# Splitting 392 edge chunks into 256 counted ones in 68 groups and 136 gathered ones, with two buffers for the count blocks

### What does this kernel compute?

```python
def prop(h):
    return jax.ops.segment_sum(w[:, None] * h[row], col, num_segments=n)   # w = -dis[row] * (row != col) * dis[col]
tx0 = x
out = tx0 @ weight[0]
tx1 = prop(x)
out = out + tx1 @ weight[1]
for k in range(2, weight.shape[0]):          # weight.shape[0] == 4
    tx2 = 2.0 * prop(tx1) - tx0
    out = out + tx2 @ weight[k]
    tx0, tx1 = (tx1, tx2)
return out + bias
```

### What does the change do?

Six groups of three chunks fewer and seventeen groups of two more give 256 counted chunks in 68 groups; 136 chunks are left to gather, in 17 steps of 8 chunks and 4 groups. The count blocks pass through two buffers of SBUF in place of three, block g being loaded when block g - 2 has been multiplied. In the second layer's pass the keys are counted 8 chunks a step in 32 steps, in place of 5 a step in 48, through eight key windows in place of five, and ScalarE issues the load of a step's types before it counts and not after.

```diff
-    GROUP_SIZES = ((17, 1), (13, 1), (11, 1), (9, 1), (8, 1), (7, 2), (6, 3), (5, 5), (4, 9), (3, 23), (2, 10))
+    GROUP_SIZES = ((17, 1), (13, 1), (11, 1), (9, 1), (8, 1), (7, 2), (6, 3), (5, 5), (4, 9), (3, 17), (2, 27))
...
-    assert DSTEPS * CPS == NCH - DC and GPS * DSTEPS == G == 57
+    assert DSTEPS * CPS == NCH - DC and GPS * DSTEPS == G == 68 and GPS == 4
...
-                    KR = 5
+                    KR = 8
...
-                            def step_of(s, first):
+                            def step_of(s, first, counted=False):
                                 if not first:
                                     act.wait_ge(hot, s + 1)
                                 act.dma_start(types[:, :], A["type_line"][:, bass.ds(s * (BPS * P), BPS * P)]
                                               .broadcast_to([NZ, BPS * P])).then_inc(types_loaded, 16)
+                                if counted:
+                                    for k in range(KR):
+                                        count_same(s - 1, k)
...
-                            with act.Fori(1, STEPS) as s:
+                            with act.Fori(1, DC // KR + 1) as s:
+                                step_of(s, False, True)
+                            with act.Fori(DC // KR + 1, STEPS) as s:
                                 step_of(s, False)
-                                for k in range(KR):
-                                    count_same(s - 1, k)
...
-            AFTER = {2: 0, 4: 1, 7: 2}
-            BLOCK_BEFORE = {1: 0, 4: 1, 6: 2}
-            TURN_BEFORE = {3: 0, 5: 1}
+            CR = 2
+            AFTER = {2: 0, 4: 1, 6: 2, 7: 3}
+            BLOCK_BEFORE = {1: 0, 3: 1, 5: 2, 7: 3}
+            TURN_BEFORE = {3: 0, 5: 1, 7: 2}
...
-                counts = [sb(ctx, f"counts{k}", [P, USED], u8) for k in range(GPS)]
+                counts = [sb(ctx, f"counts{k}", [P, USED], u8) for k in range(CR)]
...
-                                for g, half in (((0, 0), (0, 1), (1, 0)), ((1, 1), (2, 0), (2, 1)))[h]:
+                                for g, half in (((0, 0), (0, 1), (1, 0), (1, 1)), ((2, 0), (2, 1), (3, 0), (3, 1)))[h]:
                                     at = slice(half * HALF, (half + 1) * HALF)
                                     sp.wait_ge(counts_used, n * (2 * GPS) + g * 2 + half + 1)
                                     sp.sem_inc(load_turn, 1)
-                                    sp.dma_start(counts[g][:, at].unsqueeze(1),
+                                    sp.dma_start(counts[g % CR][:, at].unsqueeze(1),
                                                  cells_of[bass.ds(n * GPS + g, 1), :, at].rearrange("a p z -> p a z")
-                                                 ).then_inc(counts_loaded[g][half], 16)
+                                                 ).then_inc(counts_loaded[g % CR][half], 16)
...
-                        pe.sem_inc(counts_used, 2 * GPS)
-
-                        pe.sem_inc(block_taken, 1)
-                        pe.sem_inc(block_turn, 1)
+                        pe.sem_inc(counts_used, 2 * CR)
+
+                        pe.sem_inc(block_taken, 2)
+                        pe.sem_inc(block_turn, 2)
...
-                            if g != 1:
-                                pe.wait_ge(block_taken, n * GPS + (g if g == 0 else g - 1) + 1)
+                            pe.wait_ge(block_taken, n * GPS + g + 1)
                             for half in range(2):
-                                pe.wait_ge(counts_loaded[g][half], n * 16 + 16)
+                                pe.wait_ge(counts_loaded[g % CR][half], n * 32 + (g // CR) * 16 + 16)
                                 pe.sem_inc(product_turn, 1)
                                 for b in range(half * NB // 2, (half + 1) * NB // 2):
                                     mm = pe.matmul(block_sum[g % 2][:, 0:3 * F],
-                                                   counts[g][:, b * P:(b + 1) * P].bitcast(f8),
+                                                   counts[g % CR][:, b * P:(b + 1) * P].bitcast(f8),
                                                    parts[:, b, :, :].rearrange("p k f -> p (k f)"),
                                                    start=(b == 0), stop=(b == NB - 1))
                                 mm.then_inc(counts_used, 1)
```

More of the change, by code:

```diff
@@ L81, in gnn_program @@
     cells_of = cells.rearrange("(g p r) a -> g p (r a)", p=P, r=P * P)
-    key_line = dram("key_line", [REACH + DC * 512 + 8 * (USED // 28)])
+    key_line = dram("key_line", [REACH + DC * 512 + 16 * (USED // 28)])
     guard_dram = dram("guard_dram", [1, P])
@@ L381, in edge_pass @@
                     at += 8 * WINDOW // 2
-                    parity_int = scratch[:, at:at + DC].bitcast(i32)
-                    parity = scratch[:, at + DC:at + 2 * DC]
+                    parity_int = key_window[0][:, 0:DC].bitcast(i32)
+                    parity = key_window[1][:, 0:DC]
                     guard_col = sb(ctx, "guard_col", [P, 1])
@@ L739, in _ @@
                                           ).then_inc(keys_stored, 16)
-                            act.dma_start(key_line[REACH + DC * 512:REACH + DC * 512 + 8 * (USED // 28)]
-                                          .rearrange("(a b) -> a b", a=8), zero_cells_row[0:8, :]
+                            act.dma_start(key_line[REACH + DC * 512:REACH + DC * 512 + 16 * (USED // 28)]
+                                          .rearrange("(a b) -> a b", a=16), zero_cells_row[0:16, :]
                                           ).then_inc(keys_stored, 16)
@@ L761, in _ @@
                             for k in range(KR):
-                                act.wait_ge(key_window_loaded[k], STEPS * 16)
+                                act.wait_ge(key_window_loaded[k], (DC // KR + 1) * 16)
                     if l0:
@@ L1019, in dense_pass @@
                 index_loaded = [sem(ctx, f"index_loaded{h}") for h in range(2)]
-                counts_loaded = [[sem(ctx, f"counts_loaded{k}_{half}") for half in range(2)] for k in range(GPS)]
+                counts_loaded = [[sem(ctx, f"counts_loaded{k}_{half}") for half in range(2)] for k in range(CR)]
                 counts_used = sem(ctx, "counts_used")
@@ L1100, in turn_of @@
                         def turn_of(n, g):
[L1101 to L1105, removed]
+                            pe.wait_ge(block_taken, n * GPS + g + 3)
+                            if g >= 2:
+                                pe.wait_ge(added, n * AS + AS + place["group", g - 2])
+                            else:
+                                pe.wait_ge(added, n * AS + place["group", g + 2])
                             for k in range(3):
@@ L1118, in _ @@
                                 chunk_of(n, c)
-                            turn_of(n, 2)
+                            turn_of(n, 3)
                     @block.scalar
@@ L1130, in _ @@
                             for g in range(GPS):
-                                act.wait_ge(counts_used, n * (2 * GPS) + g * 2 + 2 + 2 * GPS)
-                                if g != 1:
-                                    act.wait_ge(block_turn, n * GPS + (g if g == 0 else g - 1) + 1)
+                                act.wait_ge(counts_used, n * (2 * GPS) + g * 2 + 2 + 2 * CR)
+                                act.wait_ge(block_turn, n * GPS + g + 1)
                                 act.activation(block_rows[g % 2][:, :], block_sum[g % 2][:, 0:3 * F],
@@ L1156, in add_group @@
                         def add_group(n, g, base):
-                            dve.wait_ge(block_turn, n * GPS + g + 2)
+                            dve.wait_ge(block_turn, n * GPS + g + 3)
                             dve.wait_ge(added, n * AS + AS + place["group", g] - 1)
@@ L1180, in _ @@
                             add_chunk(n, CPS - 1, base_of(n, CPS - 1))
-                            add_group(n, 2, group_base_of(n, 2))
+                            add_group(n, 3, group_base_of(n, 3))
             clear_used()
```

### What did one profiled run look like?

How to read it: one execution, slowest core, us unless ns; L and a number is a source line. 1 busy time by engine, 2 the same in 40 slices (tenths; PEclk the granted TensorE clock), 3 DMA queues, 4 the chain that set the end, 5 groups by cost and what they waited for, 6 DMA issues and landing times. The chain is left out here.

```text
span 11589.5 us, 202068 instructions
## 1 busy us (share of the span) xinstructions
PE 5869.2 (51%) x47058; PEld 4839.9 (42%) x47058; DVE 5329.5 (46%) x22698; ACT 2279.7 (20%) x7270; POOL 8338.2 (72%) x7621
## 2 busy tenths in 40 slices
PE   3444444743333333676137777777754444444441
PEld 2333333532222223566137767767743333333331
DVE  6666666555555555777112222232253333333335
ACT  1111111424445445100000020020032222222221
POOL 6777777256666665677777757757758888888886
PEclk9999999955555555777569878988955555555555
DMA  3222223253333333566124434434445555555554
GB/s 101 79 79 79 79 79 79 104 88 84 87 85 87 85 87 73 150 166 172 30 71 142 137 114 142 139 113 138 128 107 95 103 101 96 103 97 99 103 95 109
DMA packets 1070096, 1188.56 MB, mean 103 GB/s; under 512 B 625432, under 2 KB 891230, under 8 KB 1044446
## 3 DMA queue, kind: packets, MB, share of 16 engines
q1 hardware_dynamic: 561744, 951.16, 25.1%
q0 software_dynamic: 415232, 165.05, 13.8%
q10 hardware_dynamic: 93040, 71.51, 2.5%
HBM read 991.93 MB, written 195.09 MB: 102 GB/s over the span
## 5 line engine op out<-in xcount | busy, mean ns | idle before, releaser
L472 POOL DMA_INDIRECT gathered_p<-table_l,index_p x3136 | 3057.4, 975 | 1174.8 <-issue 927.8
L1989 POOL DMA_INDIRECT sum<-summed_p,row_index_p x1568 | 2465.8, 1573 | 525.1 <-issue 464.1
L512 PE MATMUL chunk_sum_p<-onehot_p,gathered_p 128*48 128x128 f32 x6272 | 1509.3, 422 | 1910.9 <-DVE onehot_p L645 1387.7
L1062 POOL DMA_INDIRECT gathered_p<-table_l,index_p x1824 | 1743.9, 956 | 714.4 <-issue 545.8
L512 PEld LDWEIGHTS chunk_sum_p<-onehot_p,gathered_p 128*48 128x48 f32 x6272 | 1139.2, 196 | 2209.6 <-DVE onehot_p L645 1335.3
L1094 PE MATMUL block_sum_p<-parts_p,counts_p 128*128 128x144 bf16 x16758 | 1172.0, 236 | 0.0
L1094 PEld LDWEIGHTS block_sum_p<-parts_p,counts_p 128*128 128x128 fp8e4 x16758 | 1140.4, 103 | 42.1 <-issue 42.1
L855 POOL DMA_INDIRECT cells<-count_p,cell_index_p x960 | 941.8, 981 | 299.6 <-issue 219.0
L1083 PE MATMUL chunk_sum_p<-onehot_p,gathered_p 128*48 128x128 f32 x3648 | 521.8, 295 | 927.9 <-DMA gathered_p<-table_l,index_p 874.9
L2010 PE MATMUL hid_ps_p<-attr_t_p,filter_w_p 80*96 80x256 f32 x784 | 452.1, 680 | 904.5 <-DMA attr_t_p<-in_ea_t 904.5
L1153 DVE TENSOR_TENSOR accT_p<-accT_p,chunk_sum_p 48x128 f32 x456 | 127.5, 280 | 1578.9 <-PE chunk_sum_p L1083 1526.5
(11 more groups left out here) (248 smaller groups left out, 9873.1 us busy)
## 6 DMA issues: line engine op xcount, KB each, us to landing
counts_p<-cells SPq DMA_DIRECT2D x342, 784.0 KB, 5.8
line_p<-in_src_lines SPq DMA_DIRECT2D x392, 256.0 KB
line_p<-in_dst_lines SPq DMA_DIRECT2D x392, 256.0 KB
dst_b_p<-in_dst_lines SPq DMA_DIRECT2D x98, 1024.0 KB
src_b_p<-in_src_lines SPq DMA_DIRECT2D x98, 1024.0 KB, 7.9
cells<-zero_cells_row_p SPq DMA_DIRECT2D x57, 1568.0 KB
gathered_p<-table_l,index_p POOLq DMA_INDIRECT x4960, 2.4
attr_p<-in_attr SPq DMA_DIRECT2D x98, 384.0 KB, 3.7
```

The costliest lines, as they stand in the source:

```text
L472: pool.indirect_dma_start(gathered[c][:, j, :], None, table, bass.IndirectOffsetOnAxis(ap=index[c // HC][:, t:t + 1], axis=0),).then_inc(r ...
L512: mm = pe.matmul(chunk_sum[c % PB][0:F, 0:WIN], gathered[c][:, j, 0:F], onehot[c % OH][:, j, :], start=(j == 0), stop=(j == 3))
L1062: pool.indirect_dma_start(gathered[c][:, j, :], None, table_l2, bass.IndirectOffsetOnAxis(ap=index[c // HC][:, t:t + 1], axis=0),).then_in ...
L1989: pool.indirect_dma_start(sums[(c % 2) * 4 + j], bass.IndirectOffsetOnAxis(ap=index[c // HC][:, t:t + 1], axis=0), summed[c % 4][:, j, :], ...
```

### What were the times without the change?

| what | us |
|---|---|
| median of 3 runs (lowest, highest) | 11597.85 (11590.61, 11598.5) |
| the profiled execution, time / span | 11591.63 / 11589.5 |
| GpSimd (POOL) busy | 8338.2 (72%) |
| TensorE (PE) busy | 5869.2 (51%) |
| VectorE (DVE) busy | 5329.5 (46%) |
| ScalarE (ACT) busy | 2279.7 (20%) |

### Did it help?

Change in run time: -2.7%.

The changed kernel takes 11286.35 us (median of 4 runs, 11280.7 to 11292.01), the kernel before 11596.79 us: a ratio of 0.9733 (95% interval 0.9716 to 0.975), or 310 us less.

The account below looks back on a forecast made before the run. GpSimd was taken to bound three of the four stages touched. The terms -241 - 205 + 80 + 47 gave -319 us; with 25 us put back, the forecast was 11,303 us, between 11,225 and 11,395.

Parts of the forecast that it names:

- two narrow fits: TensorE at some 38 of 40 us a step in the sums, ScalarE at 39 us in the second layer's pass; 25 us put back.
- The sums: Third layer: GpSimd's gathers bound a 40.1 us step; two steps fewer in each of three sums remove 241 us.
- The slower outcome: Third layer's sums: TensorE bounds at clock 0.75, 46 us a step; with 40 us lost to ScalarE, near 11,625 us; slower 0.03.
- The second layer's pass: Types loaded ahead of counting: step from 44.4 to 40.2 us, about 195 us over 48 steps.
- 10 at its end: End of the second layer's pass, where no counting is left: some 10 us gained.
- ScalarE's narrow fit: Second layer's pass: 64 in place of 40 activations estimated at 39 us a step, with half a step of slack.
- The zeroing: Behind the first layer's pass: eleven more 1.6 MB blocks ahead of the degrees, at 374 GB/s, +47 us.
- The scatters: Count pass: 64 more scatters at 1.25 us each, its end being GpSimd alone, +80 us.

### Why was the prediction right?

The forecast was 11,303 us, from a gain of 241 us in the sums and 205 us in the second layer's pass against 80 us of scatters and 47 us of zeroing, with 25 us put back for two narrow fits: ScalarE in the second layer's pass and TensorE in the sums. The kernel took 11286.35 us, 310 us less than before. The tests told of below ran on another chip, where the kernel before takes 11571.6 us and the changed one, by its ratio of 0.9733, an estimated 11,263.

- **The main cause is two gains, both on stretches that GpSimd ends: 234 us in the third layer's sums and 198 us in the second layer's pass.** Scatters take back 82 us and the zeroing some 45 between the first two passes. These four terms make -305 us where -319 had been summed. The 25 us put back were not needed: both fits held, and the sum without them, 11,278 us, lies nearer to the measured time.
- **The sums.** The step was: GpSimd's gathers, 1.25 us each, bound a step of 40 us, and TensorE at 38 us still fits. Two steps fewer in each of three sums gave 234 us of the 241: the gathers themselves took 238 us less, and the two breaks between sums, 70 to 74 us each, grew by 4 together. TensorE was busy 180.44 / 5 = 36.1 us of a step; GpSimd waited for it 3.4 us in 399 gathers. With a third of the product's columns left out the kernel took 11260.15 us, and its sums 2204.9 us where kernels with all columns on the same chip took 2205.2 and 2205.9, so TensorE's 36 us cost nothing. The slower outcome rested on a granted clock of 0.75, from a stretch that holds the break between two sums; within the sums the clock was 0.98.
- **The second layer's pass.** The step was: VectorE's wait for node types is passed on to GpSimd as 4.1 us a step, and loading them ahead of the counting brings the step from 44.4 to 40.2 us. That is what happened (by the gathers 44.3 to 40.6 us), and it is the order that did it: with only the load moved ahead in the kernel before, and nothing else of the change, 201.5 us went. Before, a loop of 44.3 us ran through ScalarE: load, one-hot, product, copy, 25.6 us of counting, next load.
- **What the prediction did not say is that the split needs the new order.** The larger split counts 8 chunks a step. With the load left behind them the kernel took 11835.08 us, 263 us more than before: the loop grew from 44.3 to 58.3 us in the counted steps. The order alone is 202 us faster and the split alone 263 us slower, and together they are some 310 us faster; they do not add up.
- **The gain of this pass was forecast in two terms that hold only as a sum.** 195 us were forecast within the pass and 10 at its end, "where no counting is left". By GpSimd's gathers it was 165 and 33, by VectorE's one-hots 188 and 11; the sum, 198 us against 205, does not depend on where the line is drawn. By the gathers a step came down to 40.6 us and not 40.2, and the second step grew from 77.1 to 84.9 us; why it grew was not tested. At the end, before, the last gather stood 50.3 us ahead of the next stage, against 17.5 us now. Of these 33 us, 22 are a wait for ScalarE, which before still counted behind the last product: after its last sum of a chunk TensorE stood idle 30.0 us, and 7.8 us now. The other 11 are TensorE's lag: its last sum of a chunk ended 14.4 us after the last gather before, and 3.8 us now. This came from the order and not from where the counting ends: with the load alone moved ahead, and keys counted to the last step, the end is 17.4 us too.
- **ScalarE's narrow fit** was put at 39 us of work in a step of 40. It took 40.2 us: in the counted steps the one-hots follow each other at that pace, and ScalarE waits for no other engine, while GpSimd's 32 gathers take (759.9 + 240.5) / 789 x 32 = 40.6 us. So it fits by some 0.4 us a step. VectorE still waits 9.4 us a step for the types, and GpSimd inherits almost nothing of it; how much later they could come was not tested. The Trainium skill, page "ScalarE: Activation LUTs", section "What ACT_TABLE_LOAD costs", gives an activation with a bias column as about 280 ns and 0.833 ns for each element, which makes an estimate of 497 ns for these 260. The traces agree, with 500 and 496 ns.
- **The zeroing** was put at 47 us from 1.6 MB a block at 374 GB/s. The stretch from the last gather of the first layer's pass to the first of the second's grew by 44.7 us, from 280.9 to 325.6. With the blocks moved into the steps of the pass it was 275.3 us, and the kernel 38 us faster than a version that leaves them behind, on the same chip. The rate was right (374 GB/s while every engine idles). The Trainium skill, page "DMA: Bandwidth & Descriptors", section "Queues, rings and completion order", says that a DMA engine consumes the descriptors of a ring in order. The trace is in keeping with that: the load of the degrees, issued once their store has landed, came 11.5 us after the store's issue behind 19 blocks, and 1.5 us after it before.
- **The scatters** were put at 80 us from 1.25 us each; 64 more took 82.5.

### What carries over to other kernels?

Where an engine with idle time both feeds a loop and does long work of its own, look at what stands ahead of the feeding instruction in its queue: moving one DMA ahead of 25 us of counting gave 202 us. Test a wait by whether the engine that ends last inherits it: VectorE's wait for the same DMA went from 13.7 to 9.4 us a step, and the part that reached GpSimd from 4.1 to almost nothing. Parts of a change that share a loop have to be measured together, and work that is queued behind a stage "to be hidden" should be priced against what stands behind it in the same queue.

### What did the runs show of the hardware that was not expected?

- TensorE's granted clock rose with its work in the sums: 0.85 with 96-column products, 0.98 with 144-column ones at four groups a step, 0.91 at three groups (shares of 2.4 GHz; each a mean between its two levels, 1.2 and 2.4 GHz). The fourth group cost 36.1 - 30.6 = 5.5 us of busy time in a step where 7.6 had been forecast, and a product took 324.2 / 4893 = 66 ns in place of 69; that the clock is the reason fits these numbers but was not tested by itself.
- SyncE's issue itself stalls behind large stores: 8 zeroing DMAs of 1.6 MB took 31.4 us to issue and 19 took 78.76, 3.9 to 4.1 us each, where a single one takes 0.40 us.
